# A decoder layer whose matrix work is re-ordered: scores, then values, of two head pairs side by side

### What does this kernel compute?

```python
# 8 batches; 16 heads of 64; context of 512 rows
h = rmsnorm(layernorm(x)) * norm_scale
q, k, v = (einsum('bsd,dhe->bshe', h, w) for w in (wq, wk, wv))
p = softmax(einsum('bqhd,bkhd->bhqk', q * 64**-0.5, k))      # 256 x 256 for each head
x = x + einsum('bqhe,hed->bqd', einsum('bhqk,bkhd->bqhd', p, v), w_out) + b_out
n = layernorm(x)                                             # cross attention, one head of 128
p = softmax((n @ Wq.T + bq) @ (ctx @ Wk.T).T * 128**-0.5)
x = x + (p @ (ctx @ Wv.T + bv)) @ Wo.T + bo
x = x + quantised_ffn(layernorm(x))                          # uint8 activations, int8 weights
```

### What was edited?

The steps, their places and the counting of tasks go; each engine has a written order for the first batch, for a mid batch and for the last one. Scores of two pairs are issued one after the other, and so are values of two pairs. Seven PSUM banks are handed to whatever product is next, and every kind of product has semaphores of its own. GpSimd waits for `xn1`, `xn2` or `xn3`, the normalisation that VectorE makes from the inverse root, before it scales the next probabilities. The arithmetic and the number of matmuls stay.

```diff
-PLACE = {(0, 0): "TC", (0, 2): "W2", (1, 0): "W1", ...
...
-        score_bank = [bank("score0"), bank("score1")]
-        turned_bank = bank("turned_bank")
-        q_banks = [bank("q_bank0"), bank("q_bank1")]
-        side_bank = bank("side_bank")
-        o_bank = bank("o_bank")
+        banks = [bank(f"bank{k}") for k in range(7)]
         acc_bank = bank("acc_bank")
...
+            def mid(b, p, i):            # TensorE
+                pe.wait_ge(exp_done, b * H + 4)
+                pe.wait_ge(pT_done, b * H)
+                values(7, 1 - p, banks[2])
...
+                turn_context(1 - p, banks[6], ct_raw)
...
+                project_out(6)
...
+                turn_probs(0, banks[3])
...
+                turn_probs(1, banks[2])
+                project_out(7)
+                project_qk(4, p, banks[5])
+                pe.wait_ge(prob_done, b * H + 3)
+                turn_probs(2, banks[1])
...
+                turn_probs(3, banks[6])
+                pe.wait_ge(exp_done, b * H + 5)
+                project_values(3, p, banks[0])
+                pe.wait_ge(pT_done, b * H + 1)
+                project_values(2, p, banks[3])
+                pe.wait_ge(exp_done, b * H + 6)
+                pe.wait_ge(pT_done, b * H + 3)
+                scores(3, banks[4], banks[1])
+                pe.wait_ge(q_lo_done, b * PAIRS + 5)
+                scores(4, banks[6], banks[2])
+                pe.wait_ge(v_done[2], b + 1)
+                values(0, p, banks[0])
+                values(1, p, banks[5])
...
+                cross_queries(banks[3])
...
+                scores(5, banks[6], banks[5])
...
+                values(2, p, banks[0])
...
+                values(3, p, banks[2])
...
+                scores(6, banks[4], banks[6])
...
+                scores(7, banks[0], banks[1])
...
+                values(4, p, banks[5])
...
+                values(5, p, banks[6])
...
+                scores(0, banks[0], banks[2])
...
+                scores(1, banks[5], banks[4])
...
+                turn_probs(15, banks[2])
+                pe.wait_ge(exp_done, b * H + 20)
+                pe.wait_ge(x2_done, b)
+                scores(2, banks[0], banks[4])
+                values(6, p, banks[5])
...
+            def mid(b, p, i):            # GpSimd
+                pool.wait_ge(rinv_done, b * H + 5)
+                scale_probs(4)
+                pool.wait_ge(ln_mv[1], b)
+                root_of_moments(1, b)
+                pool.wait_ge(xn2_done, b)
+                scale_probs(5)
+                pool.wait_ge(ln_veps[0], b + 2)
+                inverse_root(0, b + 2)
+                pool.wait_ge(xn1_done, b + 2)
+                scale_probs(6)
+                scale_probs(7)
...
```

More of the change, by code:

```diff
@@ L91, in decoder_layer @@
     LAST = B - 1
[L94 to L116, removed]
     def wait(eng, sem, value):
@@ L363, in decoder_layer @@
         y_raw = sem("y_raw")
-        ROUNDED_BY_ACT = [(0, FT - 1), (1, FT - 2), (1, FT - 1)]
[L368 to L399, removed]
+        x_rinv_done = sem("x_rinv_done")
@@ new lines, in decoder_layer @@
+        xw_raw = sem("xw_raw")
+        xw_hi_done = sem("xw_hi_done")
+        xw_free = sem("xw_free")
+        xe_raw = sem("xe_raw")
+        xe_free = sem("xe_free")
+        th_raw = sem("th_raw")
+        ht_hi_done = sem("ht_hi_done")
+        ht_lo_done = sem("ht_lo_done")
+        w_raw = [sem(f"w_raw{k}") for k in range(4)]
+        v_done = [sem(f"v_done{k}") for k in range(4)]
+        ct_raw = sem("ct_raw")
+        ct_hi_done = sem("ct_hi_done")
+        ct_lo_done = sem("ct_lo_done")
@@ new lines, in decoder_layer @@
+        xt_raw = sem("xt_raw")
+        xt_hi_done = sem("xt_hi_done")
+        xt_lo_done = sem("xt_lo_done")
+        qx_raw = sem("qx_raw")
+        qx_hi_done = sem("qx_hi_done")
+        qx_lo_done = sem("qx_lo_done")
+        sx_raw = [sem(f"sx_raw{t}") for t in range(2)]
+        x_max_done = [sem(f"x_max_done{t}") for t in range(2)]
+        x_exp_done = [sem(f"x_exp_done{t}") for t in range(2)]
+        px_raw = [sem(f"px_raw{t}") for t in range(2)]
+        px_hi_done = [sem(f"px_hi_done{t}") for t in range(2)]
@@ new lines, in project_out, with project_values, turn_normed @@
+                done.then_inc(acc_raw, 1)
+            def project_values(quarter, vp, bank):
+                t, half = quarter // 2, quarter % 2
+                rows, cols = slice(t * P, (t + 1) * P), slice(half * 512, half * 512 + 512)
+                three_passes(bank[:], ht_hi[:, vp, rows], ht_lo[:, vp, rows], wv_hi[:, cols], wv_lo[:, cols]
+                             ).then_inc(w_raw[quarter], 1)
+            def turn_normed(normed, bank, done):
+                for t in range(QT):
+                    turned = nc.tensor.transpose(bank[:, t * P:(t + 1) * P], normed[:, t, :], ident[:])
+                turned.then_inc(done, 1)
@@ new lines, in turn_context, with cross_weights @@
+            def turn_context(cp, bank, done):
+                for t in range(CT):
+                    turned = nc.tensor.transpose(bank[:, t * P:(t + 1) * P], c_sb[:, cp, t, :], ident[:])
+                turned.then_inc(done, 1)
+            def cross_weights(bank):
+                pe.wait_ge(load_cross, 16 * 8)
+                nc.tensor.matmul(bank[:, 0:D], xwq_sb[:], xwk_sb[:], start=True, stop=True)
+                nc.tensor.matmul(bank[:, D:D + 1], xwk_sb[:], xbq_sb[:], start=True, stop=True)
+                nc.tensor.transpose(bank[:, 2 * D:3 * D], xwo_sb[:], ident[:]).then_inc(xw_raw, 1)
@@ new lines, in cross_out_weights, with cross_queries, cross_scores @@
+            def cross_out_weights(bank):
+                nc.tensor.matmul(bank[:, 0:D], xwv_sb[:], xwoT[:], start=True, stop=True)
+                nc.tensor.matmul(bank[:, D:2 * D], xbv_wide[:], xwoT[:], start=True, stop=True).then_inc(xe_raw, 1)
+            def cross_queries(bank):
+                three_passes(bank[:, 0:S], c_hi[:], c_lo[:], x2T_hi[:], x2T_lo[:]).then_inc(qx_raw, 1)
+            def cross_scores(t, bank):
+                rows = slice(t * P, (t + 1) * P)
+                three_passes(bank[:], qx_hi[:, rows], qx_lo[:, rows], cT_hi[:], cT_lo[:]).then_inc(sx_raw[t], 1)
@@ new lines, in turn_cross_probs, with weigh_context @@
+            def turn_cross_probs(t, bank):
+                for kt in range(CT):
+                    turned = nc.tensor.transpose(bank[:, kt * P:(kt + 1) * P], x_prob[:, t, kt * P:(kt + 1) * P], ident[:])
+                turned.then_inc(px_raw[t], 1)
+            def weigh_context(bank):
+                passes = ((c_rows_hi, x_pT_hi), (c_rows_lo, x_pT_hi), (c_rows_hi, x_pT_lo))
+                for kt in range(CT):
+                    for n, (rows, probs) in enumerate(passes):
+                        done = nc.tensor.matmul(bank[:, 0:S], rows[:, kt, :], probs[:, kt].rearrange("p t q -> p (t q)"),
+                                                start=(kt == 0 and n == 0), stop=(kt == CT - 1 and n == 2))
+                done.then_inc(u_raw, 1)
@@ L630, in keep_warm, with cross_out @@
+            def cross_out(bank):
+                for t in range(QT):
+                    done = nc.tensor.matmul(bank[:, t * D:(t + 1) * D], uT[:, t * P:(t + 1) * P], e_sb[:],
+                                            start=True, stop=True)
+                done.then_inc(ox_raw, 1)
             def keep_warm(count, lhs, rhs, dst):
@@ L644, in _ @@
[L644 to L655 removed]
+            keep_warm(9, ident[:], ident[:], banks[0][:, 0:P])
+            pe.wait_ge(xn1_done, 1)
@@ L659, in _ @@
+            turn_normed(xn1, banks[3], th_raw)
+            keep_warm(2, ident[:], ident[:], banks[0][:, 0:P])
+            first()
+            with pe.Fori(0, (B - 2) // 2) as i:
+                mid(i * 2 + 1, 1, i)
+                mid(i * 2 + 2, 0, i)
+            last()
             pe.wait_ge(pT_done, B * H)
-            values(PAIRS - 1, (2, 3), LAST % 2, score_bank[0])
+            values(PAIRS - 1, LAST % 2, score_bank[0])
             pe.wait_ge(o_done, B * PAIRS - 1)
@@ new lines, in exps, with keep_values, keep_projected @@
+                    done = nc.scalar.activation(prob[:, head % 8, t, :], bank[:, t * S:(t + 1) * S], ACT.Exp,
+                                                bias=negmax[:, head % 8, t:t + 1], scale=1.0,
+                                                accum_out=rowsum[:, head % 8, t:t + 1])
+                done.then_inc(exp_done, 1)
+            def keep_values(pair, bank):
+                copy(oT[:, pair % 2], bank[:, 0:S]).then_inc(o_done, 1)
+            def keep_projected(quarter, vp, bank):
+                t, half = quarter // 2, quarter % 2
+                copy(v_sb[:, vp, t, half * 512:half * 512 + 512], bank[:]).then_inc(v_done[quarter], 1)
@@ L898, in _ @@
             act.wait_ge(load_scale, 16)
-            side("start", -1, 0, "TH")
+            act.wait_ge(th_raw, 1)
+            rows_hi(0, banks[3])
             act.wait_ge(load_wq[1], 16)
```

(313 more changed lines are left out.)

1392 lines of the change are left out of this document (956 added, 436 removed).

### What did one profiled run look like?

One profiled execution on the slowest core, in us unless ns is written; L12 is line 12 of the kernel. 1 busy time (PEld: TensorE's weight loads), 2 busy tenths in 40 slices (PEclk: granted clock), 3 DMA queues, 4 the chain that ended last, 5 costly groups with the idle time before them and its releaser, 6 DMA issues.

```text
span 378.9 us, 9147 instructions
## 1 busy us (share of the span) xinstructions
PE 370.8 (98%) x3045; PEld 287.8 (76%) x3045; DVE 318.5 (84%) x769; ACT 258.1 (68%) x808; POOL 176.1 (46%) x202
## 2 busy tenths in 40 slices
PE   7999999999999999999999999999999999999996
PEld 7778877888778887788777887788787877776533
DVE  4898889879898889878988889878987988876895
ACT  4876667766777577766677667766776678735665
POOL 2665445555464545545564446635455435521000
PEclk9999999999999999999999999999999999999998
DMA  7500000001000100001000100000000100000003
GB/s 241 162 16 2 2 0 2 3 1 43 2 3 0 43 0 0 0 0 42 0 0 0 42 0 0 0 10 31 0 0 0 28 2 2 2 2 0 2 0 111
DMA packets 7190, 7.50 MB, mean 20 GB/s; under 512 B 1280, under 2 KB 5120, under 8 KB 7168
## 3 DMA queue, kind: packets, MB, share of 16 engines
q1 hardware_dynamic: 6736, 6.69, 5.7%
q10 hardware_dynamic: 432, 0.52, 0.5%
HBM read 6.16 MB, written 1.05 MB: 19 GB/s over the span
## 4 chain that ended last, share of the span: by engine, by line
PE 83%; DVE 7%; ACT 4%; issue 3%; DMA 1%; POOL 1%; ACTq 0%; POOLq 0%; DVEq 0%
PE o_bank L509 15%; PE turned_bank L500 14%; PE score L490 13%; PE acc_bank L516 7%; PE side_bank L459 4%; PE q_bank L459 3%; PE q_bank L461 3%; PE q_bank L460 3%; PE side_bank L460 3%; PE side_bank L461 3%; PE side_bank L570 3%; PE side_bank L632 2%; ACT prob L805 2%; DVE negmax L985 2%; PE side_bank L563 2%
## 5 line engine op out<-in xcount | busy, mean ns | idle before, releaser
L1377 POOL TENSOR_TENSOR prob<-prob,rinv 128x512 f32<-128x512 f32 x128 | 133.0, 1041 | 146.4 <-DVE rinv L989 146.4
L805 ACT ACTIVATE prob<-score,negmax 128x256 f32<-128x256 f32 x248 | 115.1, 474 | 37.1 <-DVE negmax L985 35.5
L992 DVE COPY pT<-turned_bank 128x512 f32<-128x512 f32 x124 | 84.2, 679 | 14.0 <-PE turned_bank L500 12.4
L985 DVE TENSOR_REDUCE negmax<-score 128x2 f32<-128x512 f32 x124 | 84.4, 681 | 2.7 <-PE score L490 0.7
L500 PE MATMUL turned_bank<-ident,prob 128*128 128x128 f32 x496 | 76.8, 277 | 0.3 <-DVE pT L992 0.2
L509 PE MATMUL o_bank<-pT,v_sb 128*64 128x256 f32 x504 | 68.3, 392 | 0.0
L500 PEld LDWEIGHTS turned_bank<-ident,prob 128*128 128x128 f32 x496 | 56.4, 141 | 8.4 <-POOL prob L1377 0.7
L805 ACT ACTIVATION_READ_ACCUMULATOR prob<-score,negmax 128x1 f32 x248 | 50.9, 205 | 0.0
L977 DVE TENSOR_TENSOR q_lo<-q_bank,q_hi 128x512 fp32r<-128x512 f32 x63 | 43.4, 688 | 8.3 <-ACT q_hi L796 6.7
L509 PEld LDWEIGHTS o_bank<-pT,v_sb 128*64 128x64 f32 x504 | 30.5, 136 | 19.7 <-issue 9.0
L490 PE MATMUL score<-q_hi 64*128 64x256 f32 x248 | 41.6, 330 | 0.2
(11 more groups left out here) (252 smaller groups left out, 665.1 us busy)
## 6 DMA issues: line engine op xcount, KB each, us to landing
c_sb<-in_ctx_dram SPq DMA_DIRECT2D x8, 256.0 KB, 2.7
x_sb<-in_x_dram SPq DMA_DIRECT2D x8, 128.0 KB, 2.4
out_dram<-xn_all SPq DMA_DIRECT2D x4, 256.0 KB, 2.2
big<-in_L_attn_wk_dram ACTq DMA_DIRECT2D x2, 256.0 KB, 4.7
big<-in_L_attn_wq_dram SPq DMA_DIRECT2D x2, 256.0 KB, 4.9
big<-in_L_attn_wv_dram SPq DMA_DIRECT2D x2, 256.0 KB, 5.9
wo_sb<-in_L_attn_w_out_dram SPq DMA_DIRECT2D x1, 512.0 KB, 6.9
w_sb<-in_L_ffn_w_dram SPq DMA_DIRECT2D x2, 256.0 KB, 4.4
```

The source lines that it names most:

```text
L805: last = nc.scalar.activation(prob[:, slot, t, :], banks[r][:, t * S:(t + 1) * S], ACT.Exp, bias=negmax[:, slot, t:t + 1], scale=1.0, accu ...
L985: nc.vector.tensor_reduce(negmax[:, slot], banks[r][:].rearrange("p (t k) -> p t k", k=S), X_AXIS, ALU.max, negate=True).then_inc(max_done, 1)
L992: nc.vector.tensor_copy(pT[:, slot].rearrange("p k q -> p (k q)"), bank[:]).then_inc(pT_done, 1)
L1377: nc.gpsimd.tensor_tensor(prob[:, slot], prob[:, slot], rinv[:, slot].unsqueeze(2).to_broadcast([P, QT, S]), ALU.mult).then_inc(prob_done, 1)
```

### How fast was the old version?

| what | before |
| --- | --- |
| time, median of 3 (lowest to highest) | 381.24 us (380.97 to 381.95) |
| the profiled execution's own time | 380.68 us |
| its span | 378.9 us |
| PE busy, weight loads beside it | 370.8 us (98%), 287.8 us (76%) |
| DVE busy | 318.5 us (84%) |
| ACT busy | 258.1 us (68%) |
| POOL busy | 176.1 us (46%) |
| chain that ended last, PE's share | 83% |
| in one stretch of 42 us (149 to 191) | PE 42.00, DVE 36.54, ACT 29.45, POOL 21.62 us |
| granted TensorE clock in that stretch | 1.00 |

### What was expected?

The prediction took TensorE to bound the kernel. A net gain of 1.7 us a batch, about 13 us over eight, against 4 us allowed for new waits, led to a forecast of 372 us, between 364 and 381.

### Faster or slower?

Run time went down by 3.2%.

| what | before | after |
| --- | --- | --- |
| time, median of 4 (lowest to highest) | 381.41 us (380.97 to 381.95) | 369.03 us (367.65 to 369.94) |
| ratio of the times (95% interval) | | 0.9675 (0.9658 to 0.9692) |
| the profiled execution's own time | 380.68 us | 367.65 us |
| its span | 378.9 us | 365.8 us |
| one mid batch (start of its weighing of the context to that of the next) | 41.73 us | 40.06 us |

A forecast was written before the change was run, and what follows sets the result against it.

The forecast's parts named there:

- The gain of fewer changes: TensorE, each batch: fewer changes of the array's shape save a net 1.7 us, about 13 us over eight batches.
- that of the scores: TensorE, mid batch: scores in five groups instead of eight save 3 x 0.19 = 0.6 us for coming and going.
- For values 0.27 us: TensorE, mid batch: values in four groups instead of eight save 4 x 0.27 = 1.1 us, entering and leaving together.
- leaving: TensorE going from values to other work: 0.10 us, an estimate equal to the price scores pay on entering.
- more changes between transposes and projections: TensorE, mid batch: more changes between full transposes and projections take back about 0.3 us.
- New waits: Whole kernel: an allowance of 4 us for new waits, some of them at the start.
- the first projection: Start of the kernel: it now waits for the low half of the rows too, within the 4 us allowed.
- The feared burst: TensorE waits 0.6 us for a bank or turned head at four double groups a batch: 2.4 us lost, about 387 us.
- GpSimd's waits behind its roots: GpSimd, mid batch: they fall into its slack, as it is busy 21.6 of 42 us, but may delay single turned heads.

### Why was the prediction right, and where its terms were off?

The forecast was 372 us, between 364 and 381; measured were 369.03 us against 381.41. The main cause of the measured gain is the one it named: TensorE, which bounds the kernel, changes the shape of its array less often, as scores (64*128) and values (128*64) of two pairs stand side by side. With scores and values put in alternating order in three groups of a mid batch, and the same banks, waits and matmuls, 6.4 of the 12.4 us are gone (375.46 us), and a group whose rows show no wait takes 0.33 us more. With three pairs of scores alone taken apart the kernel took 375.88 us, with two of four pairs of values alone 373.52 us. Added up, those two (they didn't run together) take back 11.4 us. So the free order and the banks seem to have brought little by themselves; they are what lets two pairs stand together. This last step is an inference: the new order without any pairs was not run, though before the change TensorE was busy for 42.00 of 42 us in a mid batch, so that a better order had no idle time to save there. One price fits all of it: a mid batch has 14 changes of shape instead of 27 and saves 2.28 us before new waits, 0.18 us a change, and where pairs are taken apart a change costs 0.17 to 0.20 us.

- *The gain of fewer changes was put at 1.7 us a batch before any waits.* It is 2.28 us in a mid batch's rows. The term that was mis-sized is that of the scores: 0.19 us a pair, read from the scores' own rows, where taking a pair apart cost 0.37 to 0.41 us in the rows without a new wait or one that went, since the task between pays too (behind scores, four transposes take 0.58 us ahead of scores, 0.41 us ahead of a projection). For values 0.27 us had been taken, with 0.10 us guessed for leaving; two values together save 0.15 us there, and taking a pair apart cost 0.34 us without waits. For more changes between transposes and projections 0.3 us had been taken off; the projections' sum in a mid batch stayed, 13.08 us against 13.11. The 13 us or so that the forecast had spread over eight batches are 13.7 us in the six mid batches alone, and the first and the last batch add to them, so the median came out 3 us below the forecast.
- *New waits were put at 4 us over the whole.* They are 0.58 us in a mid batch, 3.5 us in six, both for VectorE, and 1.6 us in the last batch, where TensorE waits 1.87 us for a normalisation instead of 0.28: some 5 us, a little more than allowed. At the start the first projection does wait longer, 0.71 us for the low half of its rows where it waited 0.36 us for the high half, but the start as a whole gains: the first mid batch begins 2.2 us earlier, at 50.72 instead of 52.92 us. The causes of that gain were not tried by a run; the first batch's order pairs scores and values too.
- *The feared burst, 0.6 us at each of four groups a batch, did not come.* A whole mid batch waits about that much once.
- *GpSimd's waits behind its roots fall into its slack.* They do, but this was half of the matter, and the step missed what they are for. Without them alone, and with the rest of the change in place, the kernel took 383.72 us, slower than before the change. The new order bunches the heads, so that GpSimd has a multiplication of 1.04 us ready as soon as a root is done, and VectorE's normalisation, which that root releases, has to wait until it ends: 0.34 us becomes up to 1.08. The pair of normalisations where one batch ends and the next begins takes 1.96 instead of 0.60 us, with TensorE waiting 1.64 instead of 0.29 us behind it, and the wait for the second normalisation of a batch grows from 0.13 to 0.83 us: 2.05 us a mid batch, 12.3 us in six. Before the change GpSimd was idle at that place, waiting for the next inverse row sum, and no normalisation ran beside a multiplication. So these waits bring no time over the kernel before, but 14.7 us of the new order hang on them.

The Trainium skill, "TensorEngine Tiling (Array Packing)", Key Properties, says that changing the tiling mode drains the engine. The traces show TensorE losing time at each change, 0.17 to 0.20 us here with both sides counted, which fits a drain; no row shows the drain itself. The Trainium skill, "SBUF — State Buffer", Who interferes with whom, says that VectorE and GpSimd share a pair of ports under an exclusive lock, that `tensor_scalar` can take it, and that the second to issue blocks until the first is done. The rows agree: each of the 33 normalisations that began while a 1.04 us multiplication of GpSimd was running ended 0.08 us after it.

### What carries over to other kernels?

Where TensorE never idles, look for changes of the array's shape in its timeline: compare the start-to-start time of one piece by what stands ahead and behind it, and count the neighbour's share too (a change cost 0.17 to 0.20 us here). Pieces of one shape are worth putting together even if that takes more banks and a few new waits. When an order is made tighter, look at which pairs of VectorE and GpSimd instructions now run at once; a wait that costs the slack engine 0.8 us can save the bound engine more.

### What was not expected of the hardware?

A border between two shapes is paid by both sides: the piece ahead is held up as well as the first rows behind. Four transposes take 0.44 us ahead of other 128-column work and 0.53 us ahead of values or scores; the 0.36 us ahead of a projection are no gain, as the projection's first row then takes 0.20 us instead of 0.12. And a VectorE instruction of 0.34 us, one input and one output in SBUF, took up to 1.08 us when it began beside a GpSimd multiplication, ending 0.08 us after it, while VectorE's copies out of PSUM kept their mean of 681 ns with GpSimd's waits and without.
